# Four-layer graph network on one core: edge features summed inside attention in column groups of the array, and no weight scatters in the build stage

## The chip, the cores and the metric

One core of a Trainium2 chip runs the whole program in one launch. The metric is device time in microseconds, the median of the runs; lower is better. The kernel before takes 4741.62 us (3 runs, 4739.67 to 4746.57).

## What is computed

6250 nodes with 128 features, 206250 edges sorted by destination. Each layer takes h = relu(layernorm(x)) and adds its result to x:

```python
# layer 0: attention over incoming edges
e = sum(Q[receiver] * K[sender]) * scale;  w = exp(e - max per receiver)
x += h + (segment_sum(w * V[sender]) / segment_sum(w)) @ Wo
# layer 1: node and edge features
neigh = segment_sum(h[src] + edge_feat, dst)
x += leaky_relu((2 * h + neigh) @ W1 + b1) @ W2 + b2
# layer 2: sum over outgoing edges, two dense layers with batchnorm
# layer 3: weighted sum
x += segment_sum(h[src] * edge_weight, dst)
```

`edge_feat` is an input of 206250 rows of 512 bytes (`edge_attr_128`), in the order of the edges. Its sum over the edges of each node does not depend on any layer.

## The kernel before

The graph is turned into dense matrices over tiles of 128 nodes (49 tiles, `HI`). The program is a chain of stages with a barrier of all engines between them:

- **Setup and build** (`setup_stage`, `count_stage`): the edges are packed, and a matrix of edge counts (49 tiles of 1.6 MB, f16) is built by DVE's one-hot tiles and PE's matmuls and stored to DRAM as `edge_counts`. Meanwhile POOL clears the matrix of edge weights `dense_weights` (49 x 3.1 MB), waits for it, and begins to scatter.
- **Weight scatters** (`scatter_weights`, L403 before): 1612 indirect DMAs on POOL's queue, each adding 128 edge weights to single elements of `dense_weights`. They are needed by the last layer alone (`dense_weighted_stage`). Each stage issues a fixed number of them, from the table `SHARES`; scatter n waits until scatter n - 4 has landed. A stage ends when all engines are through, POOL's share included. Up to n0 nothing else needs POOL.
- **n0, t0, q**: normalisation, transposition and projection (stages of 10 to 40 us, as all others of such names: n, t, h, a, b, p, v, o, bn).
- **Attention** (`attention_stage`): for each of 49 tiles t and 13 chunks k (4 tiles of senders each), PE transposes the exponentials (L1110), multiplies the chunk before with h (L1121) and computes scores of tile t + 1, two chunks ahead (L1100). DVE masks the scores of t + 1 (L1183) and weighs the transposed exponentials with the counts (L1201). ScalarE takes exponentials (L1165), and in the last four chunks turns the transposed counts of tile t + 2 into masks (L1153). SP loads the counts of each tile twice: by a transposing DMA (L1081) for the masks, and plainly (L1085); it stores the result of a tile (L1089). All these are f32, and one f32 matmul shows as two MATMUL rows in the trace.
- **Layer 1** (`dense_in_stage`, d1 below, L762 to L845): for each tile PE does 49 matmuls of counts with h in three bf16 parts (L808), then 36 f32 matmuls of one-hot tiles with edge features (L815). DVE makes each one-hot tile (L841, node numbers against the key of each edge in `feature_keys`). ScalarE's queue loads 36 x 128 edge rows for a tile in four DMAs of 576 KB (L796), from the edge at which the tile starts (`value_load` of `starts`, L792). SP loads counts into two buffers (L785). DVE merges both sums (L827 to L831).
- **Layer 2** (`dense_out_stage`), **layer 3** (normalisation n3, `dense_weighted_stage`), and after each layer a `general_stage` that has one trip for graphs like this one.

Of the kernel before, what the change touches and what calls it, by code (L numbers as in the profile page):

```python
# [4 lines left out]
F32 = mybir.dt.float32  # L5
# [27 lines left out]
FEATURE_SLOTS = 36  # L33
ROWS_F = 3 * FEATURE_SLOTS
GROUPS_F = -(-HI // 3)
HOT_F = 16
# [62 lines left out]
def setup_stage(nc, c, io):  # L99
# [23 lines left out]
    with semaphores(nc, "s_") as sem:  # L123
# [7 lines left out]
        with nc.Block() as block:  # L131
# [66 lines left out]
            def _(dve):  # L198
# [49 lines left out]
                link(nc.vector.tensor_scalar(both[:, 4:8], starts, float(EDGES - FEATURE_SLOTS * P), None, ALU.min))  # L248
# [216 lines left out]
def tile_start(c, t):  # L465

    at = BLOCKS + t * PER_TILE
    return c.starts[0:1, at:at + 1]


def count_stage(nc, c):
# [21 lines left out]
    first_i, first_f, fq, term = (column[:, k:k + 1] for k in range(4))  # L493
    first_i = first_i.bitcast(I32)
# [18 lines left out]
    with semaphores(nc, "c_") as sem:  # L513
# [8 lines left out]
        with nc.Block() as block:  # L522
# [24 lines left out]
            def _(sp):  # L547
# [5 lines left out]
                for t in range(HI):  # L553
                    at = sp.value_load(tile_start(c, t), min_val=0, max_val=EDGES - FEATURE_SLOTS * P)
                    row = t % 3 * FEATURE_SLOTS
                    sp.dma_start(rows_f[row:row + FEATURE_SLOTS, t // 3 * P:(t // 3 + 1) * P],
                                 c.packed[bass.ds(at, FEATURE_SLOTS * P)].rearrange("(k e) -> k e", e=P)
                                 ).then_inc(features_loaded, 16)
                    sp.wait_ge(evacuated, PER_TILE * (t + 1))
                    sp.dma_start(c.counts[t], tiles[t % TILES_B]).then_inc(stored[t % TILES_B], 16)  # L560
# [4 lines left out]
            def _(dve):  # L565
# [53 lines left out]
                nc.vector.tensor_scalar(fq, first_f, float(FEATURE_SLOTS), float(P), ALU.is_ge, ALU.mult)  # L619
                link(nc.vector.tensor_scalar(term, first_f, float(2 * FEATURE_SLOTS), float(P), ALU.is_ge, ALU.mult))  # L620
                link(nc.vector.tensor_tensor(fq, fq, term, ALU.add))
                link(nc.vector.tensor_scalar(shift_f, shift_f, float(3 * P), fq, ALU.mult, ALU.add))
                dve.wait_ge(features_loaded, 16 * HI)
# [11 lines left out]
                nc.vector.scalar_tensor_tensor(out=inside_f, in0=off_f[0:ROWS_F, :], scalar=float(P), in1=inside_f,  # L635
# [126 lines left out]
def dense_in_stage(nc, c, edge_features):  # L762

    count_tiles = [c.ht[:, k * HI * P // 2:(k + 1) * HI * P // 2].bitcast(F16).rearrange("p (h d) -> p h d", d=P)
                   for k in range(2)]
    part = FEATURE_SLOTS // 4
    loads = [c.work[:, k * part * D:(k + 1) * part * D].rearrange("p (k f) -> p k f", f=D) for k in range(4)]
    hots = [c.work[:, 4 * part * D + k * P:4 * part * D + (k + 1) * P] for k in range(HOT_F)]
    rows3 = tile_view(c.rows2)
    sums = [c.small[:, 0:D], c.small[:, D:2 * D]]  # L770
    with semaphores(nc, "d1_") as sem:
        counts_loaded = [sem(f"counts_loaded{k}") for k in range(2)]
        features_loaded = [sem(f"features_loaded{k}") for k in range(4)]
        dense_done, hot_ready, hot_used = sem("dense_done"), sem("hot_ready"), sem("hot_used")
        dve_step, merged = sem("dve_step"), sem("merged")
        with nc.Block() as block:
# [4 lines left out]
            @block.sync  # L781
            def _(sp):
                for t in range(HI):
                    if t >= 2:
                        sp.wait_ge(dense_done, t - 1)  # L785
                    sp.dma_start(count_tiles[t % 2], c.counts[t].rearrange("p (h d) -> p h d", d=P)
                                 ).then_inc(counts_loaded[t % 2], 16)
# [799 lines left out]
```

## Time and profile before

| | us |
|---|---|
| median of 3 runs | 4741.62 |
| the profiled execution | 4743.46 |
| its span, from first to last instruction | 4741.7 |
| PE busy | 3689.5 |
| DVE busy | 2265.8 |
| POOL busy | 2620.0 |
| scatters (L403) | 1612, 1568 ns each in the mean |

A busy share averages over stages with different limits. As every stage ends in a barrier, the span is the sum of the stages, and each stage is as long as the engine in it that ends last. The profile lists instructions by line; a row of a timeline has the start, the length, the instruction and, in brackets, the idle time of the engine before it and what ended it.

### The profile page before, as it was taken

To read this page: it belongs to the slowest core of one execution; us is meant where nothing else is said; L and a number is where in the kernel's file an instruction comes from. 1 tells how busy PE (TensorE), PEld (TensorE's weight loads), DVE (VectorE), ACT (ScalarE), POOL (GpSimd) and SP (SyncE) were. 2 spreads that over 40 slices of the span, in tenths; PEclk is the share of its full clock that TensorE was granted. 3 is DMA by queue.
4 is the path that set the end of the run, shared out by engine and by line. 5 is a ranking of instruction groups with operands and counts; after the bars stand their busy time and mean duration, and the time that the engine had idled before them with its cause. 6 is when DMAs were issued, how large, how long until landed. Compare 5 with 4: busy or idle time off the path is not lost. (4 is left out here: it accounts for less than half of the span.)

```text
span 4741.7 us, 65780 instructions
## 1 busy us (share of the span) xinstructions
PE 3689.5 (78%) x25023; PEld 2827.1 (60%) x25023; DVE 2265.8 (48%) x6910; ACT 1142.6 (24%) x1394; POOL 2620.0 (55%) x1712
## 2 busy tenths in 40 slices
PE   4777740027999999999953999999738897289997
PEld 3555530014777777777742878788524453189997
DVE  7999970034666666666635656555441102400000
ACT  2555530014545555455513000000120000200000
POOL 2000148867887878788316888788378884600000
PEclk8999975558999999999976999999879998689998
DMA  7999952239676776767633999999459996277774
GB/s 283 406 407 403 401 174 0 0 62 200 116 134 113 130 121 119 132 112 133 118 102 79 254 246 250 252 244 253 99 86 167 166 167 111 24 320 293 292 296 165
DMA packets 1212083, 881.10 MB, mean 186 GB/s; under 512 B 870135, under 2 KB 1156570, under 8 KB 1186427
## 3 DMA queue, kind: packets, MB, share of 16 engines
q1 hardware_dynamic: 696098, 507.18, 38.3%
q0 software_dynamic: 259984, 163.39, 19.8%
q10 hardware_dynamic: 255688, 206.33, 14.1%
q8 instruction: 201, 3.29, 0.3%
q14 instruction: 112, 0.91, 0.1%
HBM read 445.68 MB, written 273.68 MB: 152 GB/s over the span
## 5 line engine op out<-in xcount | busy, mean ns | idle before, releaser
L403 POOL DMA_INDIRECT dense_weights<-edge_w,place x1612 | 2527.7, 1568 | 716.6 <-issue 438.1
L1201 DVE TENSOR_TENSOR arena<-ps,arena 128x512 f32<-128x512 f32 (+1 forms) x637 | 420.5, 660 | 474.2 <-PE ps L1110 471.5
L1100 PE MATMUL ps<-arena 128*128 128x512 f32 (+1 forms) x1274 | 613.3, 571 | 38.0 <-DVE maxima L1183 36.8
L1121 PE MATMUL ps<-arena 128*128 128x129 f32 x4802 | 632.6, 275 | 0.3 <-DVE arena L1201 0.3
L441 PE MATMUL ps<-arena 128*128 128x128 f32 x4802 | 538.7, 276 | 58.9 <-DMA arena<-dense_weights 58.9
L1121 PEld LDWEIGHTS ps<-arena 128*128 128x128 f32 x4802 | 582.4, 191 | 1.6 <-issue 0.5
L441 PEld LDWEIGHTS ps<-arena 128*128 128x128 f32 x4802 | 538.5, 193 | 59.1 <-DMA arena<-dense_weights 59.1
L679 PE MATMUL ps<-arena 128*128 128x294 f16 (+5 forms) x2744 | 442.6, 299 | 152.9 <-DVE arena L613 151.6
L841 DVE TENSOR_SCALAR arena<-node_numbers,feature_keys 128x128 f32<-128x128 f32 x1764 | 395.2, 317 | 253.7 <-PE ps L815 247.4
L887 PE MATMUL ps<-arena 128*128 128x384 bf16 x2401 | 425.8, 333 | 115.7 <-DMA arena<-edge_counts 89.6
L679 PEld LDWEIGHTS ps<-arena 128*128 128x128 f16 x2744 | 316.9, 144 | 278.3 <-issue 131.1
L1110 PEld LDWEIGHTS ps<-ident,arena 128*128 128x128 f32 x2401 | 298.6, 141 | 279.8 <-issue 261.0
L613 DVE TENSOR_SCALAR arena<-arena 128x392 f16<-128x392 f16 (+3 forms) x1960 | 460.1, 311 | 0.0
L1165 ACT ACTIVATE arena<-arena,shift 128x512 f32<-128x512 f32 (+1 forms) x637 | 393.1, 683 | 254.3 <-DVE shift L1190 254.3
L808 PE MATMUL ps<-arena 128*128 128x384 bf16 x2401 | 400.3, 327 | 69.6 <-DMA arena<-edge_counts 69.6
L1183 DVE CUSTOM_DVE_ANT_0 arena<-ps,arena 128x512 f32<-128x512 f32 (+1 forms) x637 | 413.6, 650 | 58.0 <-ACT arena L1153 54.2
L887 PEld LDWEIGHTS ps<-arena 128*128 128x128 f16 x2401 | 227.1, 99 | 314.2 <-DMA arena<-edge_counts 140.2
L1153 ACT ACTIVATE arena<-arena,far_col 128x1536 bf16<-128x1536 f16 x196 | 311.2, 1590 | 416.4 <-DMA arena<-edge_counts 383.0
L815 PEld LDWEIGHTS ps<-arena 128*128 128x128 f32 x3528 | 400.3, 192 | 3.2
L815 PE MATMUL ps<-arena 128*128 128x128 f32 x3528 | 401.8, 275 | 0.0
L714 ACT ACTIVATE arena<-ps 128x784 f16<-128x784 f32 x392 | 322.9, 824 | 271.6 <-PE ps L679 268.8
L320 PE MATMUL ps<-ident,arena 128*128 128x128 f32 x350 | 61.3, 331 | 416.7 <-PEq L75 412.6
(245 smaller groups left out, 1982.7 us busy)
## 6 DMA issues: line engine op xcount, KB each, us to landing
dense_weights<-arena POOLq DMA_DIRECT2D x49, 3136.0 KB, 36.8
arena<-edge_counts SPq DMA_DIRECT2D x98, 1568.0 KB
arena<-in_edge_attr_dram ACTq DMA_DIRECT2D x196, 576.0 KB
arena<-dense_weights SPq DMA_DIRECT2D x25, 3136.0 KB
edge_counts<-arena SPq DMA_DIRECT2D x49, 1568.0 KB, 11.1
arena<-dense_weights ACTq DMA_DIRECT2D x24, 3136.0 KB
dense_weights<-edge_w,place POOLq DMA_INDIRECT x1612
h_table<-arena SPq DMA_DIRECT2D x16, 640.0 KB
```

What stands on the lines that cost most here:

```text
L403: nc.gpsimd.indirect_dma_start(c.dense_weights[:, :], bass.IndirectOffsetOnAxis(ap=c.place[:, j:j + 1], axis=0), c.weight[:, j:j + 1], Non ...
L441: last = nc.tensor.matmul(c.psum[t % 2][:, 0:D], ring[t % depth][:, h * P:(h + 1) * P], rows3[:, h, :], start=(h == 0), stop=(h == HI - 1))
L613: nc.vector.tensor_scalar(hot[n % HOT][:, 0:HI * WIDTH[k]], pattern[:, start_of[k]:start_of[k + 1]], hi_keys[:, q, k, b:b + 1], None, ALU. ...
L679: last = nc.tensor.matmul(banks[b % 3][:, d0:d1, 0:HI], low, spread[:, d0 - FIRST_D[k]:d1 - FIRST_D[k], :], start=(k == opens[e]), stop=(k ...
L808: last = nc.tensor.matmul(dense[:, 0:3 * D], count_tiles[t % 2][:, h, :], c.h_parts[:, h, :, :], start=(h == 0), stop=(h == HI - 1))
L815: last = nc.tensor.matmul(feats[:, 0:D], hots[m % HOT_F], loads[k // part][:, k % part, :], start=(k == 0), stop=(k == FEATURE_SLOTS - 1)) ...
L841: nc.vector.tensor_scalar(hots[m % HOT_F], c.node_f[:, :], c.feature_keys[:, col:col + 1], None, ALU.is_equal).then_inc(hot_ready, 1)
L887: last = nc.tensor.matmul(c.psum[k % 8][:, 0:3 * D], ring[n % depth][:, q, :], c.h_parts[:, t, :, :], start=(t == 0), stop=(t == HI - 1))
L1100: nc.tensor.matmul(ps_score[n % 3][:, 0:m * P], queries[:, t * P:(t + 1) * P], c.ht[:, a * P:(a + m) * P], start=True, stop=True).then_inc ...
L1121: last = nc.tensor.matmul(ps_sum[t % 2][:, 0:D + 1], turned[n % 4][:, q, :], h_rows[:, a + q, :], start=(a + q == 0), stop=(a + q == HI - 1))
L1183: nc.vector.tensor_tensor_reduce(out=score[:, a * P:(a + m) * P], in0=ps_score[n % 3][:, 0:m * P], in1=c.mask_tiles[t % 2][:, a:a + m, :]. ...
L1201: nc.vector.tensor_tensor(turned[n % 4][:, 0:m, :], ps_turn[n % 3][:, 0:m * P].rearrange("p (h d) -> p h d", d=P), c.count_tiles[t % 2][:, ...
```

## The change

1. **No scatters in the build.** The table that shares out the 1612 scatters is written anew: build 180 to 0, attention 643 to 830, d1 ("in") 390 to 215, layer 2 ("out") 240 to 250, n3 14 to 133, and the 21 other small stages from 145 to 184 in all.
2. **Edge features are summed in attention.** The 128 nodes of a tile are taken as 4 spans of 32. Each span reads its own 10 x 128 edge rows from where its edges start; span i's one-hot tile has 32 columns and its sum goes to partitions 32 i to 32 i + 31 of PSUM, a column group of the array. A tile has 5 steps of 2 slots x 4 spans = 8 f32 matmuls (40 a tile, each with 128 moving columns). Slots rise from 36 to 40 for each tile.
3. ScalarE's queue loads each step with 4 DMAs of 128 KB, each with its own `value_load`, into one of two buffers; it issues step m + 2 after it has waited for PE to be through with step m.
4. DVE makes the 8 one-hot tiles of a step in one instruction, and copies a tile's sum out of PSUM; SP stores it to `feature_sums`.
5. In d1 the 36 matmuls, the 36 one-hot tiles and the feature loads are gone. `feature_sums` (3.2 MB) is loaded at once. Counts go through four buffers in place of two, and PSUM through four banks.
6. In the build, SP loads the keys by span: 4 DMAs of 10 x 128 edges a tile in place of one of 36 x 128.

```diff
-SHARES = {"build": 180, "n0": 14, "t0": 4, "q": 5, "attention": 643, "a0": 4, "v": 5, "o": 5, "b0": 4, "n1": 14, "h1": 8,
-          "in": 390, "a1": 4, "p1": 5, "p2": 5, "b1": 4, "n2": 14, "h2": 8, "out": 240, "a2": 4, "p3": 5, "bn1": 12, "p4": 5,
-          "bn2": 12, "b2": 4, "n3": 14}
+SHARES = {"build": 0, "n0": 16, "t0": 5, "q": 7, "attention": 830, "a0": 5, "v": 7, "o": 7, "b0": 5, "n1": 17, "h1": 11,
+          "in": 215, "a1": 5, "p1": 7, "p2": 7, "b1": 5, "n2": 17, "h2": 11, "out": 250, "a2": 5, "p3": 7, "bn1": 14, "p4": 7,
+          "bn2": 14, "b2": 5, "n3": 133}
...
+def span_start(c, eng, t, i):
+
+    at = BLOCKS + t * PER_TILE + i * (SPAN // BLOCK)
+    return eng.value_load(c.starts[0:1, at:at + 1], min_val=0, max_val=EDGES - SPAN_SLOTS * P)
...
 # dense_in_stage, tensor
-                    for k in range(FEATURE_SLOTS):
-                        if k % part == 0:
-                            pe.wait_ge(features_loaded[k // part], 16 * (t + 1))
-                        pe.wait_ge(hot_ready, m + 1)
-                        last = nc.tensor.matmul(feats[:, 0:D], hots[m % HOT_F], loads[k // part][:, k % part, :],
-                                                start=(k == 0), stop=(k == FEATURE_SLOTS - 1)).then_inc(hot_used, 1)
-                        m += 1
...
 # attention_stage
+        step_at = {2: 0, 4: 1, 7: 2, 9: 3, 11: 4}
+        feature_sum = [ps_sum[(k + 1) % 2][:, 256:256 + D] for k in range(2)]
...
+                def sum_features(t, j):
+                    m = STEPS * t + j
+                    pe.wait_ge(edges_matched, m + 1)
+                    pe.wait_ge(features_loaded[m % 2], 16 * SPANS * (m // 2 + 1))
+                    for k in range(STEP_SLOTS):
+                        for i in range(SPANS):
+                            spot = (i * STEP_SLOTS + k) * SPAN
+                            last = nc.tensor.matmul(feature_sum[t % 2][i * SPAN:(i + 1) * SPAN, :], edge_hot[m % 2][:, spot:spot + SPAN],
+                                                    feature_rows[m % 2][:, i, k, :], start=(j == 0 and k == 0),
+                                                    stop=(j == STEPS - 1 and k == STEP_SLOTS - 1))
+                    last.then_inc(features_used, 1)
...
+                        if k in step_at:
+                            sum_features(t, step_at[k])
...
+                def load_features(m):
+                    t, j = divmod(m, STEPS)
+                    for i in range(SPANS):
+                        at = span_start(c, act, t, i)
+                        act.dma_start(feature_rows[m % 2][:, i, :, :],
+                                      c.edge_features[bass.ds(at + j * STEP_SLOTS * P, STEP_SLOTS * P), :]
+                                      .rearrange("(k e) f -> e k f", e=P)).then_inc(features_loaded[m % 2], 16)
+
+                load_at = {1: -1, 5: 0, 7: 1, 10: 2, 12: 3}
+                load_features(0)
+                load_features(1)
...
+                        if k in load_at:
+                            m = STEPS * t + load_at[k]
+                            if 0 <= m and m + 2 < STEPS * HI:
+                                act.wait_ge(features_used, m + 1)
+                                load_features(m + 2)
...
+                def match_edges(t, j):
+                    m = STEPS * t + j
+                    if m >= 2:
+                        dve.wait_ge(features_used, m - 1)
+                    nc.vector.tensor_tensor(
+                        edge_hot[m % 2].rearrange("p (i k d) -> p i k d", i=SPANS, d=SPAN),
+                        c.node_f[:, 0:SPAN].unsqueeze(1).unsqueeze(1).to_broadcast([P, SPANS, STEP_SLOTS, SPAN]),
+                        keys4[:, t, :, j * STEP_SLOTS:(j + 1) * STEP_SLOTS].unsqueeze(3).to_broadcast([P, SPANS, STEP_SLOTS, SPAN]),
+                        ALU.is_equal).then_inc(edges_matched, 1)
```

Where the instructions stand: first POOL's queue from the build to attention, before and now (L403 and L407 are the scatter, L94 and L98 the clearing of the weight matrix, L1071 and L1056 the entry to attention).

```order
L94 DMA dense_weights<-arena 128x8x784 x49
L92 DMA dense_weights<-arena 16x1x49
L403 DMA dense_weights<-edge_w,place 67108864x1 x180
L522 UNCONDITIONAL_BRANCH
...
L1071 UNCONDITIONAL_BRANCH
L403 DMA dense_weights<-edge_w,place 67108864x1 x643
```

```order
L98 DMA dense_weights<-arena 128x8x784 x49
L96 DMA dense_weights<-arena 16x1x49
L526 UNCONDITIONAL_BRANCH
...
L1056 UNCONDITIONAL_BRANCH
L407 DMA dense_weights<-edge_w,place 67108864x1 x830
```

The 180 scatters behind the clearing are gone from the build stage, and attention has 187 more.

Second, ScalarE in attention, first tile: masks (L1153, now L1155), exponentials (L1165, now L1178), and in the changed kernel the loads of edge rows (L1161) with the register loads of their addresses (L472).

```order
L1165 ACTIVATE arena<-arena,shift 128x512 x10
L1153 ACTIVATE arena<-arena,far_col 128x1536
L1165 ACTIVATE arena<-arena,shift 128x512
...
L1165 ACTIVATE arena<-arena,shift 128x128
L1153 ACTIVATE arena<-arena,far_col 128x1664
```

```order
L1178 ACTIVATE arena<-arena,shift 128x512 x6
L472 TENSOR_LOAD starts
L472 ISA x2
L1161 ISA
L1161 DMA arena<-in_edge_attr_dram 128x2x128
...
L1178 ACTIVATE arena<-arena,shift 128x512 x2
L472 TENSOR_LOAD starts
L472 ISA x2
L1161 ISA
L1161 DMA feature_rows<-in_edge_attr_dram 128x2x128
```

Ten exponentials in a row are now broken by two rounds of four loads each; a tile has five such rounds, 20 loads.

Third, PE in attention (L1110, now L1098: transposes; L1121, now L1109: sums; L1100, now L1088: scores; L1120: the new matmuls of a step).

```order
L1110 MATMUL ps<-ident,arena 128x128 x4
L1121 MATMUL ps<-arena 128x129 x4
L1100 MATMUL ps<-arena 128x512
L1110 MATMUL ps<-ident,arena 128x128 x4
L1121 MATMUL ps<-arena 128x129 x4
```

```order
L1098 MATMUL ps<-ident,arena 128x128 x4
L1109 MATMUL ps<-arena 128x129 x4
L1088 MATMUL ps<-arena 128x512
L1120 MATMUL ps<-arena,small 32x128 x8
L1098 MATMUL ps<-ident,arena 128x128 x4
```

After five of the thirteen chunks PE does eight matmuls with 32 output partitions before it turns the next chunk.

## Rows read from the trace of the kernel before

**Rows 1.** the page: busy time of the engines, and DMA share in 40 slices.
```profile
PE 3689.5 (78%) x25023; PEld 2827.1 (60%) x25023; DVE 2265.8 (48%) x6910; ACT 1142.6 (24%) x1394; POOL 2620.0 (55%) x1712
...
DMA  7999952239676776767633999999459996277774
```

**Rows 2.** windows of six stages: length, busy us by engine, TensorE clock, DMA share, GB/s.
```profile
0.00:678.80 678.80, 464.31 (x2862) 330.65 (x2862) 652.31 (x2326) 330.52 (x407) 99.98 (x98) 0.95 0.92 362
...
678.80:993.80 315.00, 0.00 (x0) 0.00 (x0) 0.00 (x0) 0.00 (x0) 259.00 (x168) 0.50 0.21 0
...
1062.50:2425.30 1362.80, 1321.74 (x8477) 1010.45 (x8477) 824.86 (x2107) 679.14 (x834) 995.06 (x643) 0.99 0.69 126
...
2588.10:3383.60 795.50, 786.24 (x5929) 632.10 (x5929) 464.44 (x1960) 0.00 (x0) 606.77 (x390) 0.99 0.95 246
...
3512.50:3999.60 487.10, 425.76 (x2401) 227.10 (x2401) 55.97 (x147) 0.00 (x0) 370.54 (x240) 0.96 0.99 163
...
4114.00:4153.50 39.50, 0.00 (x0) 0.00 (x0) 28.77 (x18) 6.68 (x6) 26.14 (x14) 0.51 0.43 81
```

**Rows 3.** timeline of POOL, build stage: start, length, instruction [idle before].
```profile
900.11 1.55 POOL L403 DMA_INDIRECT dense_weights<-edge_w,place  x1 [0.30 <-issue]
901.96 1.55 POOL L403 DMA_INDIRECT dense_weights<-edge_w,place  x1 [0.31 <-issue]
```

**Rows 4.** timeline of DVE, its last instruction of the build stage.
```profile
678.37 0.14 DVE L650 TENSOR_SCALAR tiles_i<-bad 128x1 int32<-128x1 f32 x1
```

**Rows 5.** groups of the page, TensorE in the stage of layer 1.
```profile
L815 PE MATMUL ps<-arena 128*128 128x128 f32 x3528 | 401.8, 275 | 0.0
...
L808 PE MATMUL ps<-arena 128*128 128x384 bf16 x2401 | 400.3, 327 | 69.6 <-DMA arena<-edge_counts 69.6
```

**Rows 6.** timeline of PE in attention, first scores of two tiles in a row.
```profile
1570.55 1.88 PE L1100 MATMUL ps<-arena 128*128 128x512 f32 x4
...
1597.45 1.88 PE L1100 MATMUL ps<-arena 128*128 128x512 f32 x4
```

**Rows 7.** timelines of POOL and SP in attention.
```profile
1063.39 1.55 POOL L403 DMA_INDIRECT dense_weights<-edge_w,place  x1 [5.48 <-POOLq L75]
...
1577.68 1.55 POOL L403 DMA_INDIRECT dense_weights<-edge_w,place  x1 [1.34 <-DMA dense_weights<-edge_w,place]
...
2308.43 1.55 POOL L403 DMA_INDIRECT dense_weights<-edge_w,place  x1 [1.29 <-DMA dense_weights<-edge_w,place]
...
1571.96 10.84 SPq L1081 DMA_TRANSPOSE arena<-edge_counts  x1
```

**Rows 8.** timeline of POOL, stage of layer 1: first and last scatter.
```profile
2588.97 1.55 POOL L403 DMA_INDIRECT dense_weights<-edge_w,place  x1 [3.10 <-POOLq L75]
...
3336.11 1.55 POOL L403 DMA_INDIRECT dense_weights<-edge_w,place  x1 [0.30 <-issue]
```

**Rows 9.** timelines of DVE and POOL, last normalisation (n3).
```profile
4121.38 7.10 DVE L354 TENSOR_TENSOR arena<-arena,stat_a 128x1280 f32<-128x1280 f32 x5
...
4124.60 2.50 POOL L403 DMA_INDIRECT dense_weights<-edge_w,place  x1 [0.30 <-issue]
...
4142.37 2.50 POOL L403 DMA_INDIRECT dense_weights<-edge_w,place  x1 [0.30 <-issue]
```

**Rows 10.** timeline of POOL, last scatter of stage h1.
```profile
2584.33 1.55 POOL L403 DMA_INDIRECT dense_weights<-edge_w,place  x1 [0.30 <-issue]
```

**Rows 11.** lines 792 and 796 (ScalarE's queue) and 554 (SP's): ns min/median/max.
```profile
L792 ACTq TENSOR_LOAD <-starts x49: 281/290/301, 2588.3 to 3350.1; - x49
...
L796 ACTq DMA_DIRECT2D arena<-in_edge_attr_dram x196: 379/462/5172, 2589.0 to 3365.3; - x196
...
L554 SPq TENSOR_LOAD <-starts x49: 457/751/1102, 54.0 to 648.1; - x49
```

**Rows 12.** ScalarE's DMA queue, 2600 to 3300 us: packets, MB, share.
```profile
q10 hardware_dynamic: 205133, 103.60, 54.5%
```

More of the change, by code:

```diff
@@ L32 @@
 TILES_B = 3
-FEATURE_SLOTS = 36
+SPAN = 32
+SPANS = P // SPAN
+SPAN_SLOTS = 10
+STEP_SLOTS = 2
+STEPS = SPAN_SLOTS // STEP_SLOTS
+FEATURE_SLOTS = SPANS * SPAN_SLOTS
 ROWS_F = 3 * FEATURE_SLOTS
 GROUPS_F = -(-HI // 3)
-HOT_F = 16
 ROW = 1612
@@ L492, in count_stage @@
     column = take(64)
-    first_i, first_f, fq, term = (column[:, k:k + 1] for k in range(4))
-    first_i = first_i.bitcast(I32)
+    first_i, first_f, fq, q_i = (column[:, k:k + 1] for k in range(4))
+    first_i, q_i = first_i.bitcast(I32), q_i.bitcast(I32)
     counts, flags = column[:, 12:14], column[:, 16:20]
@@ L759, in _, with dense_in_stage @@
                                             ALU.subtract).then_inc(rest_two, 1)
[L762 to L768, printed above, removed]
+def dense_in_stage(nc, c):
+    tile_cols = HI * P // 2
+    depth = 4
+    count_tiles = [x.bitcast(F16).rearrange("p (h d) -> p h d", d=P)
+                   for x in (c.ht[:, 0:tile_cols], c.ht[:, tile_cols:2 * tile_cols],
+                             c.pair[:, HI * 3 * D // 2:HI * 3 * D // 2 + tile_cols], c.work[:, 2 * tile_cols:3 * tile_cols])]
+    features = c.work[:, 0:HI * D].rearrange("p (t f) -> p t f", f=D)
     rows3 = tile_view(c.rows2)
@@ L783, in _ @@
                 for t in range(HI):
[L784 to L787, printed above, removed]
+                    if t >= depth:
+                        sp.wait_ge(dense_done, t - depth + 1)
+                    sp.dma_start(count_tiles[t % depth], c.counts[t].rearrange("p (h d) -> p h d", d=P)
+                                 ).then_inc(counts_loaded[t % depth], 16)
@@ L1069, in attention_stage @@
         ps_sum = [c.psum[6 + k] for k in range(2)]
+        features_loaded = [sem(f"features_loaded{k}") for k in range(2)]
+        features_used, edges_matched = sem("features_used"), sem("edges_matched")
+        features_out, features_stored = sem("features_out"), sem("features_stored")
+        feature_rows = [x.rearrange("p (i k f) -> p i k f", i=SPANS, f=D) for x in c.feature_pair]
+        step_cols = SPANS * STEP_SLOTS * SPAN
+        edge_hot = [c.small[:, k * step_cols:(k + 1) * step_cols] for k in range(2)]
+        feature_out = c.small[:, 2 * step_cols:2 * step_cols + D]
+        step_at = {2: 0, 4: 1, 7: 2, 9: 3, 11: 4}
+        feature_sum = [ps_sum[(k + 1) % 2][:, 256:256 + D] for k in range(2)]
         with nc.Block() as block:
```

86 lines of the change are left out of this document (38 added, 48 removed).

## The prediction

> **What bounds the kernel now.** I read the page first: PE is busy for 78% of the span, POOL for 55%, and neither says much, as the stages have different limits [rows 1]. Every stage ends in a barrier, so I read windows by stage next, and in each ask which engine ends last [rows 2].
>
> - Build: in 0 to 678.8 us DVE is busy for 652.31; its last instruction starts at 678.37 [rows 4]. From 678.8 to 993.8 only POOL works, on scatters [rows 2].
> - Attention (1362.8 us): PE is busy for 1321.74 and starts a tile every 1597.45 - 1570.55 = 26.90 us without a gap [rows 2, 6]; 49 x 26.9 = 1318, and about 45 us are start and end. POOL's 643 scatters begin at 1063.39, the last at 2308.43 [rows 7]: (2308.43 - 1063.39) / 642 = 1.939 us each, done 115 us before the stage.
> - d1 (795.5 us): PE again, 786.24 us busy, half of it dense matmuls (400.3) and half feature matmuls (401.8) [rows 2, 5]. POOL's 390 scatters at (3336.11 - 2588.97) / 389 = 1.921 us [rows 8] are done 46 us before.
> - Layer 2 is held by loads and PE: 240 scatters at 1.85 us are 444 of its 487.1 us [rows 2, 3].
>
> With nothing beside them, scatters start every 901.96 - 900.11 = 1.85 us [rows 3]: 1.55 us of POOL's work and 0.30 of issue. That is a floor of the whole program: 1612 x 1.85 = 2982 us on POOL's queue, behind the clearing of the weight matrix. The change takes work from PE and leaves POOL's queue full, so I ask of each new stage whether POOL or the others end it.
>
> **The change part by part**, against the profiled span, 4741.7 us (the execution took 4743.46 by its own time, the median is 4741.62: all within 0.04%).
>
> 1. *No scatters in the build.* The stage ends with DVE at 678.8: 993.8 - 678.8 less a rest of 1 us = **-314**. SP's 196 loads of keys instead of 49, at some 0.75 us for the register load [rows 11] and 0.5 for the rest, are 5 us a tile, under tiles of 12 us (SP only waits there): nothing; without that cover it would be 147 x 1.3 = 190 us.
>
> 2. *d1.* PE keeps 400.3 us, plus 6.5 until the first counts are there and 2 for the last merge: 409. POOL needs 215 x 1.85 to 1.92 = 398 to 413. I take 410: **-385**. The loads of counts (1.6 MB a tile of 8.2 us, some 195 GB/s) stay under the 246 GB/s of the stage before [rows 2], with four buffers.
>
> 3. *n3.* 133 scatters instead of 14. The 14th starts at 4142.37, the stage ends 11 us later [rows 9, 2]. 119 more x 1.85 = 220, less 8 us of that rest: **+212**. Nothing covers them; all other engines wait.
>
> 4. *Small stages.* 39 more scatters, 72 us of POOL; most fit into the end of their stage. Where they don't: in h1 the last scatter ends at 2585.9 and the stage at 2587.8 [rows 10], so three more cost 3.6 us; the same in h2, and about 1.8 in five others. **+16** (0 to 72). Layer 2: 250 x 1.85 = 463, under 487: nothing.
>
> 5. *Attention, POOL.* 830 scatters, or 16.94 for each tile. 16.94 x 1.85 = 31.4 us a tile. To this comes what holds scatters up:
>    - While SP's transposing load runs, scatters wait for the landing of the fourth before them, as at 1577.68 [rows 7]. This is the 0.087 us by which 1.939 exceeds 1.852: 13.9 x 0.087 = 1.2 us a tile, and stays.
>    - Loads of edge rows beside them: d1 has the same loads and 1.921, 0.07 us more each with 8.3 scatters a tile: 0.6 us for 2.36 MB. I take 0.6; ends 0 and 1.2, and if the transposing load takes longer for them, 1.2 more.
>    - The one-hot instruction (128 x 256, two inputs in SBUF, 5 a tile). Such an instruction costs 7.10 / 5 = 1.42 us for 1280 columns [rows 9], so 0.28 to 0.4 us here. While those ran, scatters took 2.50 us instead of 1.55 [rows 9]; three of them, 2.5 us in 7.1. I take 1.4 x 0.35 = 0.5 us; ends 0 and 1.4. The Trainium skill, "SBUF — State Buffer", section "Who interferes with whom", says that a VectorE instruction with two SBUF inputs contends with a GpSimd one that reads SBUF, and that the later fully blocks. By that rule each of the five could stop a scatter for its whole length, 1.4 us a tile or 69 in all instead of my 25; the rows of n3 agree that it slows them.
>
>    Sum: 31.4 + 1.2 + 0.6 + 0.5 = 33.7 us a tile, 1.99 us a scatter, 830 x 1.99 = 1652, with ends of the stage **1653** (1597 with the first hold-up alone; 31.4 + 2.4 + 1.2 + 1.4 = 36.4 us a tile, 1785, with all upper ends). So attention is **+290**.
>
> 6. *Attention, the others, which must stay under 33.7 us a tile.*
>    - PE: 26.9 plus 40 f32 matmuls. Each of the old 36 took 401.8 us / 1764 = 0.228 us [rows 5], so 9.1 us if they run one after another: 36.0. If four column groups run at once, a quarter: 2.3, so 29.2 us. No row shows column groups. I take a value between, 31 to 32.
>    - ScalarE: engine work 679.14 / 49 = 13.9 us [rows 2]. New in its queue are 20 loads. One is 0.29 (register load) + 0.25 (checks, address) + 0.38 to 0.46 (DMA) [rows 11] + some gaps: 1.1 us, 22 us a tile. The queue runs ahead of the engine, so 22 lie beside 13.9; behind each round of four (4.4 us) stand exponentials for which PE waits, and there are 2.5 us per chunk: short waits, no more.
>    - Landing: a step's 0.5 MB has four or more chunks (10 us) from issue to use. Of the 16 engines' time, loads like these take 54.5% of 700 us for 103.6 MB [rows 12], so 128.5 MB take 473 us; with 0.69 x 1362.8 = 940 now and some 60 for the scatters, 1473 of 1653 us, 89%. d1 ran at 0.95 [rows 2].
>    - DVE: 824.86 / 49 = 16.8 us plus 2.5: far off.
>
> Sum: 4741.7 - 314 - 385 + 212 + 16 + 290 = 4560.7, **4561 us**. The work taken out is 400 us of PE's; as much as POOL's queue allows is gained.
>
> **The rivals.**
>
> *A. Column groups run one after another.* PE's tile is then 36.0 us, attention 49 x 36.0 + 45 = 1809 instead of 1653: **4717 us**. For it: every f32 matmul of 128 moving columns in this trace costs 0.22 us whatever surrounds it, and none has shown a discount. Against it: each group writes other partitions, and operands do not depend on each other. The Trainium skill, "TensorEngine Tiling (Array Packing)", section "Key Properties", says that tiles work in parallel, and that a change of the tiling mode drains the engine. By the first, PE's term would be the 2.3 us; the second speaks against this change, which switches ten times a tile. No row here can show either.
>
> *B. ScalarE's queue becomes the bound (slower).* It carries 20 rounds of register load and DMA in line with the exponentials. Its place: behind `features_used` and behind loads that cannot be issued because the ring is full. For it: the same register load on SP's queue took 0.75 us, not 0.29, under traffic, and a DMA issue in d1 up to 5.2 us [rows 11]; attention has transposing loads for 11 us a tile [rows 7]. At 2.0 us a round (0.75 + 0.25 + 1.0) the queue alone needs 40 us a tile: 49 x 40 + 45 = 2005 and **4913 us**. It decides from 33.7 us a tile on, and the kernel gets slower than before above (1362.8 + 471 - 45) / 49 = 36.5 us, that is 1.8 us a round. If the register load waited until the engine is empty, 22 + 13.9 = 35.9 us: 4713, still faster. Against it: medians in d1 are 0.29 and 0.46 with DMA at 0.95, and these DMAs are a quarter as large as those.
>
> *C. The gain does not show, as POOL's work only moves.* The 314 us saved in the build are 180 scatters, and all are issued later. If the upper ends of POOL's hold-ups hold (36.4 us a tile), attention takes 1785 and the total is **4693 us**. For it: loads, transposes and scatters share 16 engines at 89% and more. Against it: d1, at 0.95, loses 0.07 us a scatter.
>
> **How the numbers follow.** The forecast, POOL bounding attention at 31.4 + 1.2 to 3.5 us a tile, has a chance of 0.57, and 4505 to 4640 us; A 0.14, C 0.12, B 0.17, of which 0.13 above 4751. 8 in 10 of this lie between **4500 and 4760**. A measurement of this kernel can tell about 0.2%, 9.5 us, from no change. Faster by more: 0.57 + 0.14 + 0.12 less 0.01 of A that ends within it = 0.82; slower 0.13, of B; within 0.2% the rest of B and that 0.01: 0.05.
>
> **What the profile after would show.** Build ends at about 679 us. The first scatter is in n0. In attention the scatters run without a break to the end of the stage, 1.99 us apart, and PE shows idle time in each tile: right. If PE has none and tiles are 36 us apart, A. If POOL ends long before the stage and ScalarE's queue has issues of 1 us and more or PE waits for loads of edge rows, B. d1 takes 410 us, n3 251, with 133 scatters at 1.85. The time is wrong if tiles of attention are over 36.5 us apart, or if d1 stays above 450.

## The result, and the profile after

The changed kernel takes 4666.93 us (median of 4 runs, 4664.44 to 4673.67), the kernel before 4743.67 beside it (4 runs): a ratio of 0.984 [0.982, 0.986]. The sign was forecast and the range holds it, but 180 us were forecast (3.8%), and 77 came (1.6%). The profiled span is 4662.7 us, 102 more than the forecast sum.

The page of the changed kernel, its busy line and POOL's slices (they answer to [rows 1]), and its row for the scatters:

```profile
PE 3491.2 (75%) x25415; PEld 2514.7 (54%) x25415; DVE 1968.1 (42%) x5440; ACT 1164.3 (25%) x1395; POOL 2620.1 (56%) x1712
...
POOL 2000017777777777777784677867888578700000
...
L407 POOL DMA_INDIRECT dense_weights<-edge_w,place x1612 | 2526.4, 1567 | 806.2 <-issue 409.5
```

PE has given up 198 us and POOL's busy time is unchanged; its slices show it at 7 to 8 tenths through attention, and what tells is the idle time ahead of its scatters, 806 us. The windows of the stages, columns as in [rows 2]: build, attention, the part of attention after PE's last instruction, d1, layer 2 and n3.

```profile
0.00:680.80 680.80, 465.18 (x2862) 331.16 (x2862) 652.31 (x2326) 331.02 (x407) 76.97 (x85) 0.94 0.91 361
752.20:2445.20 1693.00, 1506.79 (x12397) 1087.43 (x12397) 918.21 (x2401) 700.30 (x834) 1289.12 (x830) 0.95 0.94 180
2350.60:2441.20 90.60, 0.00 (x1) 0.00 (x0) 0.93 (x4) 0.00 (x0) 75.86 (x49) 0.51 0.22 2
2623.80:3064.60 440.80, 393.13 (x2401) 235.79 (x2401) 73.08 (x196) 0.01 (x1) 333.90 (x215) 0.95 0.67 187
3209.80:3692.30 482.50, 429.42 (x2401) 230.20 (x2401) 56.72 (x147) 0.00 (x0) 385.99 (x250) 0.95 0.99 164
3821.90:4074.90 253.00, 0.00 (x0) 0.00 (x0) 28.64 (x18) 6.69 (x6) 209.79 (x133) 0.50 0.25 13
```

Read against the forecast's steps:

| | forecast | measured | miss |
|---|---|---|---|
| build ends | about 679 | 680.8 | 1 |
| attention | 1653 | 1693.0 | +40 |
| d1 | 410 | 440.8 | +31 |
| n3 | 251 | 253.0 | +2 |
| small stages | +16 | +47.5 | +31 |
| layer 2 | 0 | -4 | -4 |

In attention PE is done at 2350.6, and for 91 us more POOL scatters alone, 49 of them at 90.6 / 49 = 1.85 us. So POOL bounds the stage, as forecast. But over all 830 the pitch is 2.035 us (first at 752.9, last ending at 2441.2) where 1.99 was forecast, and in d1 it is 2.020. The waits of POOL's queue in 900 to 2300, in the form engine, line, what was waited for: total, times, longest.

```profile
POOL dense_weights L407 <- DMA dense_weights<-edge_w,place: 196.3, 193, 2.8
POOL dense_weights L407 <- issue: 148.5, 487, 0.3
```

487 scatters start 0.3 us after the last; 193 wait for the landing of an earlier scatter, 196.3 / 193 = 1.02 us in the mean, of which 0.30 is the gap that every scatter has. A piece of POOL's timeline shows two such waits in attention:

```profile
1515.33 1.55 POOL L407 DMA_INDIRECT dense_weights<-edge_w,place  x1 [0.30 <-issue]
1517.94 1.55 POOL L407 DMA_INDIRECT dense_weights<-edge_w,place  x1 [1.06 <-DMA dense_weights<-edge_w,place]
1519.79 1.55 POOL L407 DMA_INDIRECT dense_weights<-edge_w,place  x1 [0.30 <-issue]
...
1525.45 1.55 POOL L407 DMA_INDIRECT dense_weights<-edge_w,place  x1 [0.40 <-DMA dense_weights<-edge_w,place]
```

The instruction itself takes 1.55 us as ever. What is late is the landing of the fourth scatter before.

How late a landing is can be read from the semaphore on which the queue waits: each scatter raises it sixteen times, and the last of them is its landing. A scatter that had to wait starts 0.27 us after it. With nothing beside them scatters land 1.4 us after their instruction ends. In attention before it is 2.3 us in the median and 6.4 at the ninth decile; after, while PE works, 4.7 and 7.5. Four in flight cover 4 x 1.85 - 1.55 - 0.27 = 5.6 us. A quarter of the landings were later than that before, and 44% are now. The tail lies around that line, which is why small changes in traffic move the pitch. (The expectations below use an earlier estimate, from the order of the queue's packets: 1.1 us with nothing beside, and 3.0 and 6.6 after. It comes out lower.)

Rivals A and B are settled by rows of the trace. One step of column groups in PE's timeline:

```profile
1500.55 0.64 PE L1120 MATMUL ps<-feature_rows,small 128*32 128x128 f32 x16
1501.12 0.42 PEld L1098 LDWEIGHTS ps<-ident,arena 128*128 128x128 f32 x4 [0.20 <-issue]
1501.12 0.66 PE L1098 MATMUL ps<-ident,arena 128*128 128x128 f32 x4
```

Eight f32 matmuls (16 rows) take 1501.12 - 1500.55 = 0.57 us. One after another, at 0.228 us each, they would take 1.82. The groups run at once, and it is not that narrower weights made each matmul cheaper: taken singly, the 16 rows start in fours, the four within 0.02 us and the next four 0.11 us later, where d1 before has one row every 0.11 us. The Trainium skill, "TensorEngine Tiling (Array Packing)", section "Key Properties", says tiles work in parallel and a switch of mode drains the engine; the first agrees with the 0.57 us. For the second, the trace shows only small gaps around a step, about 0.1 us each. PE's tile is 31.1 us, in the 31 to 32 taken. That was luck, as the value was set between the two cases: the steps themselves cost 5 x 0.57 = 2.9 us a tile, near the 2.3 of the case that is true, and the rest of the 4.2 that a tile has gained is gaps around the steps and short waits.

ScalarE's loads and the one-hot instruction, from the groups by line (duration in ns: least, median, most):

```profile
L1161 ACTq DMA_DIRECT2D arena<-in_edge_attr_dram x492: 379/379/16773, 786.1 to 2345.2; - x164
...
L1161 ACTq DMA_DIRECT2D feature_rows<-in_edge_attr_dram x488: 379/379/890, 807.4 to 2340.8; - x163
```

```profile
L1243 DVE TENSOR_TENSOR small<-node_numbers,feature_keys x245: 413/420/491, 833.9 to 2346.7; 128x256 f32<-128x256 f32 x123
```

A load is issued in 0.38 us in the median under full traffic, and a round takes 1.1 us, as forecast; B as it was put is dead. The one-hot takes 0.42 us where 0.28 to 0.4 was taken.

The longest issue, 16.8 us, shows a cost that was overlooked. It is the first of the stage. ScalarE's queue issues two steps of edge rows ahead of its first masks, so those masks start 59 us after the stage does (811.2 against 752.2), where they started 33 us after it before (1095.5 against 1062.8), and PE cannot go on without them. PE's start and end of the stage are thus some 75 us and not the 45 of step 6. Under POOL's queue this costs nothing. What held that issue is not shown.

One sign that the forecast named for its own case did not come: PE shows no idle time in each tile, but is busy for 1377 of the 1400 us from 900 to 2300 (its row stands below). Nothing couples PE to the scatters before the barrier, so that what it has to spare shows as the 91 us at the end.

### The profile page after: what moved, and what is told of

Same layout as the page of the kernel before. It is cut to its first block and busy times, and to the rows that moved or that the text cites. A ratio compares the mean times of both kernels' runs of the same rounds, so it can differ in the third digit from the quotient of the medians.

```text
span 4662.7 us, 71220 instructions
## 1 busy us (share of the span) xinstructions
PE 3491.2 (75%) x25415; PEld 2514.7 (54%) x25415; DVE 1968.1 (42%) x5440; ACT 1164.3 (25%) x1395; POOL 2620.1 (56%) x1712
## 5 line engine op out<-in xcount | busy, mean ns | idle before, releaser
L407 POOL DMA_INDIRECT dense_weights<-edge_w,place x1612 | 2526.4, 1567 | 806.2 <-issue 409.5
L445 PE MATMUL ps<-arena 128*128 128x128 f32 x4802 | 538.4, 276 | 273.7 <-DMA arena<-dense_weights 273.7
L445 PEld LDWEIGHTS ps<-arena 128*128 128x128 f32 x4802 | 538.3, 193 | 273.9 <-DMA arena<-dense_weights 273.9
L1088 PE MATMUL ps<-arena 128*128 128x512 f32 (+1 forms) x1274 | 613.5, 571 | 65.1 <-DVE maxima L1201 62.9
L1109 PE MATMUL ps<-arena 128*128 128x129 f32 x4802 | 633.9, 275 | 0.3 <-DVE arena L1219 0.3
L1178 ACT ACTIVATE arena<-arena,shift 128x512 f32<-128x512 f32 (+1 forms) x637 | 410.1, 688 | 768.0 <-DVE maxima L1201 661.7
L1109 PEld LDWEIGHTS ps<-arena 128*128 128x128 f32 x4802 | 586.2, 192 | 0.5 <-issue 0.5
L684 PEld LDWEIGHTS ps<-arena 128*128 128x128 f16 x2744 | 316.8, 144 | 278.1 <-issue 132.6
L1098 PEld LDWEIGHTS ps<-ident,arena 128*128 128x128 f32 x2401 | 280.1, 141 | 243.7 <-issue 184.8
L863 PEld LDWEIGHTS ps<-arena 128*128 128x128 f16 x2401 | 230.2, 100 | 315.9 <-DMA arena<-edge_counts 135.0
L1098 PE MATMUL ps<-ident,arena 128*128 128x128 f32 x2401 | 382.1, 279 | 8.9 <-ACT arena L1178 8.5
L805 PEld LDWEIGHTS ps<-arena 128*128 128x128 f16 x2401 | 235.8, 98 | 234.6 <-DMA arena<-edge_counts 77.6
L98 POOL DMA_DIRECT2D dense_weights<-arena x49 | 56.9, 1161 | 515.3 <-DMA dense_weights<-arena 515.3
L1155 ACT ACTIVATE arena<-arena,far_col 128x1536 bf16<-128x1536 f16 x196 | 311.1, 1590 | 127.8 <-DMA arena<-edge_counts 67.2
L453 DVE SCALAR_TENSOR_TENSOR arena<-ps,good,arena 128x128 f32<-128x128 f32 x49 | 17.2, 351 | 763.4 <-PE ps L445 763.4
```

The lines of the kernel that those rows point to most:

```text
L407: nc.gpsimd.indirect_dma_start(c.dense_weights[:, :], bass.IndirectOffsetOnAxis(ap=c.place[:, j:j + 1], axis=0), c.weight[:, j:j + 1], Non ...
L445: last = nc.tensor.matmul(c.psum[t % 2][:, 0:D], ring[t % depth][:, h * P:(h + 1) * P], rows3[:, h, :], start=(h == 0), stop=(h == HI - 1))
L684: last = nc.tensor.matmul(banks[b % 3][:, d0:d1, 0:HI], low, spread[:, d0 - FIRST_D[k]:d1 - FIRST_D[k], :], start=(k == opens[e]), stop=(k ...
L805: last = nc.tensor.matmul(dense[:, 0:3 * D], count_tiles[t % depth][:, h, :], c.h_parts[:, h, :, :], start=(h == 0), stop=(h == HI - 1))
L863: last = nc.tensor.matmul(c.psum[k % 8][:, 0:3 * D], ring[n % depth][:, q, :], c.h_parts[:, t, :, :], start=(t == 0), stop=(t == HI - 1))
L1088: nc.tensor.matmul(ps_score[n % 3][:, 0:m * P], queries[:, t * P:(t + 1) * P], c.ht[:, a * P:(a + m) * P], start=True, stop=True).then_inc ...
```

## The experiments

Two theories stood for the missing time. **T1**: a scatter's landing gets late beside any traffic, and with four in flight POOL's queue feels it. **T2**: the rows of 12,544 bytes in the loads of counts are what scatters wait behind. A third, **T3**: the DMA engines are simply full. Where nothing else is said, a kernel is the change with one edit. Pitches are from the first to the last scatter of a stage.

### More scatters in flight

```diff
-PIECES = 4
+PIECES = 13
```

> The change with 13 scatters in flight instead of 4 (PIECES = 13, 124 scatters each). T1 (the hold-ups are waits for the landing of the fourth scatter before; only the latency is long): they go, pitch 1.85 to 1.87 us everywhere; attention then ends with TensorE's chain, at about 1600 instead of 1693 us, d1 with the matmuls at 408 to 415 instead of 441, n3 about 250; time 4525 to 4555 us. Theory T3 (the DMA engines have no room left while transposes, features and scatters run together, so that a deeper queue only moves the wait): pitch above 1.98 us in attention, attention over 1650, time over 4620 us.

(`PIECES` sets also how the edges are dealt out to scatters: neighbours in the queue take their 128 edges from 13 parts of the list in place of 4. The instruction takes 1.55 us in both.)

Measured: 4537.38 us (4533.55 to 4541.16), ratio to before 0.956 [0.954, 0.957]. The pitch is 1.856 us in attention and in d1, attention takes 1602 us and ends with PE's chain, d1 401. The same waits in 900 to 2200, and the window 900 to 2300:

```profile
POOL dense_weights L407 <- issue: 213.9, 701, 0.3
```

```profile
900.00:2300.00 1400.00, 1380.19 (x11398) 996.95 (x11398) 843.95 (x2207) 643.81 (x768) 1163.60 (x751) 1.00 1.02 194
```

No wait for a landing is left, with 751 scatters in the window. The change had 680 there, at the same 193 to 194 GB/s and a DMA share of 1.00 to 1.02:

```profile
900.00:2300.00 1400.00, 1377.37 (x11377) 995.33 (x11369) 842.24 (x2204) 642.26 (x765) 1055.71 (x680) 1.00 1.00 193
```

So T3 is out: engines shown as full took 10% more scatters. The landings are no earlier, 5.4 us after the instruction's end in the median and 7.4 at the ninth decile; thirteen in flight merely cover them. T1 holds, and this one number is worth 130 us.

### Fewer scatters in flight

```diff
-PIECES = 4
+PIECES = 2
```

> The change with 2 scatters in flight instead of 4. T1 gives sizes: in the change's trace a scatter alone lands about 1.1 us after its instruction ends, beside attention's traffic at 3.0 us in the median and 6.6 us at the ninth tenth. With two in flight the queue waits for every landing beyond 0.5 us or so: estimated from these, 2.9 to 3.2 us a scatter while TensorE's chain runs and 1.86 behind it. Attention: about 525 scatters in 1600 us, the other 305 in 570, so 2170 us instead of 1693; d1: 121 scatters in 400 us, 94 in 176, so 580 instead of 441. n3 and out stay at 1.85. Time about 5290 us (5150 to 5400). If the number in flight isn't what counts (T3), time 4660 to 4720.

Measured: 5336.47 us (2 runs), ratio 1.124 [1.122, 1.126]. In the window 900 to 2300 471 scatters start, 1400 / 471 = 2.97 us each; behind PE's end 276 in 510 us, 1.85.

```profile
900.00:2300.00 1400.00, 1392.69 (x11527) 1006.83 (x11527) 851.03 (x2227) 646.13 (x774) 730.70 (x471) 1.00 0.94 195
2350.00:2860.00 510.00, 0.00 (x0) 0.00 (x0) 0.00 (x0) 0.00 (x0) 426.12 (x276) 0.50 0.22 0
```

Attention takes 2113 us (2170 expected), d1 605 (580). In d1 a scatter beside the loads takes 3.75 us (107 in 399 us), where the expectation has 3.3. Layer 2 missed it, with 2.17 us a scatter and not 1.85: landings there come 2.4 us after the instruction's end, which two in flight (2 x 1.85 - 1.55 - 0.27 = 1.9 us) do not cover and four do. So the landing times give the sign in every stage, and the size in attention.

### Counts in shorter rows

```diff
-sp.dma_start(c.count_tiles[t % 2], ...)
+for u in range(7):
+    sp.dma_start(c.count_tiles[t % 2][:, 7 * u:7 * u + 7, :], ...)
 # the same in dense_in_stage
```

> The change with each load of a counts tile, in attention and in d1, as seven loads of seven columns (1792 bytes a row and load instead of 12544); the bytes are the same. Theory T2 (a scatter waits behind the long rows of counts in the DMA engines' queues): the scatters of d1 come down from 2.020 to at most 1.92 us, d1 from 441 to 415 us; those of attention from 2.035 to about 1.95, attention from 1693 to about 1625 us; the time from 4667 to about 4575 us. Theory T1 (any traffic ahead of a scatter makes its landing late, and four in flight don't cover it): row length matters little, both pitches within 0.02 us of the change's, time 4655 to 4680 us, a little more from six further issues a tile on SyncE's queue.

Measured: 4617.87 us (4603.99 to 4620.66), ratio 0.972 [0.970, 0.974], between the two theories, since the stages differ. In d1 the pitch falls from 2.020 to 1.870 and the stage from 441 to 410: T2 is right there. In attention it falls from 2.035 to 2.011 only. The waits of POOL in 2640 to 3000 (d1), first of the change, then of this kernel:

```profile
POOL dense_weights L407 <- DMA dense_weights<-edge_w,place: 43.3, 39, 4.3
POOL dense_weights L407 <- issue: 42.6, 140, 0.3
```

```profile
POOL dense_weights L407 <- issue: 59.4, 195, 0.3
```

39 waits of 1.1 us (43.3 / 39), one for each 9 us, about a tile of counts, are gone, though the same bytes are loaded. The ninth decile of the landing in d1 falls from 6.2 to 4.5 us, under the 5.6 that four in flight cover; the median stays (2.9 and 3.0). The edit changes the number of loads with the length of the rows, and no run separates the two. The Trainium skill, "DMA: Bandwidth & Descriptors", section "Queues, rings and completion order", says that a DMA engine takes turns between its queues, a packet of many descriptors at a time. By that a small element of a scatter would wait for a packet of long rows, and d1's rows agree. No run here shows the turns themselves.

### Without feature loads, and without transposing loads

Two kernels leave work out. In the first the edge features are loaded for two steps only, in the second the masks are loaded for two tiles only; the instructions on all compute engines and the plain loads of counts stay. The first leaves most edge features out of the sums, the second uses masks of an earlier tile; both serve for their times alone.

```diff
 def load_features(m):
+    if m >= 2:
+        return
```

> The change with the loads of edge features left out of attention after the first two steps (979 of 981... steps reuse what the two buffers hold), so most edge features are not summed rightly; matmuls, counts, transposing loads and scatters stay. If the feature loads are what is new in the hold-ups (T3 or T1): scatters of attention fall from 2.035 to the 1.94 us of the kernel before, attention from 1693 to about 1645, time 4620 us; d1 stays at 441. If counts rows (T2) or the one-hot instruction hold the scatters up: pitch 2.02 to 2.035, time 4655 to 4670 us.

```diff
-if t < HI:
+if t < 2:
     sp.dma_start_transpose(c.mask_tiles[t % 2], c.counts[t])...
```

> The change with the transposing loads of counts in attention left out after the first two tiles (47 of 49 tiles use masks of an earlier tile, so attention is not computed rightly); feature loads, counts loads and all scatters stay. Without feature loads the pitch was 1.921, so transposes alone cost 0.07 us a scatter; features add 0.11. Theory S (each kind of traffic holds scatters up by itself): pitch 1.853 + 0.11 = 1.965, attention about 1636 us, time about 4610 us. Theory I (features cost only because they stretch the transposing load, whose 256-byte packets are what scatters wait behind): pitch 1.85 to 1.88, attention then ends with TensorE's chain at 1600 or a little under, time 4555 to 4575 us.

(There are 245 steps, of which 243 load nothing in the first kernel; the expectation counts them wrongly. It also has 1645 us for attention at 1.94 us a scatter, where 830 x 1.94 is 1610; that is most of the 40 us by which its 4620 is missed.) Measured: 4579.70 us (4579.00 to 4583.11, ratio 0.965 [0.963, 0.967]) and 4575.03 us (4567.10 to 4576.27, 0.963 [0.961, 0.965]). The pitch in attention is 1.921 and 1.916. POOL's waits for landings in 900 to 2300, first without features, then without transposes:

```profile
POOL dense_weights L407 <- DMA dense_weights<-edge_w,place: 78.8, 98, 2.2
```

```profile
POOL dense_weights L407 <- DMA dense_weights<-edge_w,place: 57.5, 48, 2.8
```

Over the floor of 1.853 us either kind without the other costs 0.07 us a scatter (0.068 and 0.063), both together 0.182. (The plain loads of counts are in all three figures, so neither kind stands quite alone, and what the kinds have of their own is less.) Theory S (adding, 1.965 without transposes) and theory I (features cost only by stretching the transposes, 1.85 to 1.88) both miss the pitch of 1.916, though 4575.03 us lies at the end of I's 4555 to 4575: features cost something without transposes, and with them more than the sum. That fits T1, where only the tail beyond 5.6 us costs: without features 18% of the landings lie beyond it, without transposes 9%, with both 44% (ninth deciles 6.1, 5.4 and 7.5 us).

The one-hot instruction costs the scatters next to nothing. With 13 in flight, where no wait for a landing is left, the pitch with it is 1.856, and 1.853 in the kernel before, which has none. And of the change's scatters, 61 start while a one-hot runs: they take 1.62 us in the mean and 1.79 at most, 4.3 us in all or 0.09 a tile. 196 others have a one-hot start beside them later, and take 1.55 like the rest.

### The two halves of the change alone

The kernel before with the new `SHARES` (scatters moved, features not):

```diff
 # kernel before
-SHARES = {"build": 180, ... "attention": 643, ... "in": 390, ... "out": 240, ... "n3": 14}
+SHARES = {"build": 0, ... "attention": 830, ... "in": 215, ... "out": 250, ... "n3": 133}
```

> The kernel before with the change's shares of scatters only; edge features are still summed in d1, 36 matmuls a tile. Build 680 instead of 994 (-314), n3 +212, small stages +47, d1 stays with TensorE at 795. Attention has 830 scatters beside transposing loads and counts but without loads of edge features and one-hot instructions: at 1.94 us each (the pitch of the kernel before, if the features make the difference) it takes 1645 us, and the time is about 4970 us; at 2.035 (if the scatters' own density or the transposes do) 1693 and about 5018 us. Either way slower than before: the two halves of the change need each other.

And the change with the old `SHARES` (features moved, scatters not), the same lines the other way round:

> The change with the shares of scatters of the kernel before (180 in the build, 643 in attention, 390 in d1, 14 in n3): edge features are summed in attention, but no scatter is moved. Build ends at 994 again (+314 against the change), n3 is 39 us again (-212), the small stages lose 47. Attention has only 643 scatters and ends with TensorE's chain, at about 1600 us. In d1 390 scatters follow each other beside dense loads: at the change's 2.020 us that is 788 and the stage about 795 us, as long as it was before although TensorE has half the work. Sum 4741.7 + 237 - 0 - 4 = 4975 us. Rival: scatters in d1 come faster again when features don't matter (1.90 us, 750 us), time about 4930 us. Either way slower than the kernel before: moved features alone don't pay.

Measured: 4931.34 us (4927.43 to 4931.55), ratio 1.038 [1.037, 1.040], and 4960.91 us (4958.98 to 4966.00), ratio 1.045 [1.043, 1.047]. Each half alone is slower than the kernel before, by 184 and 212 us; together they are faster. In the first, scatters in attention come at 1.923 us and end at 2346.6, long after PE (2109). The 4970 us expected are missed by 39, again because 830 x 1.94 is 1610 and not 1645. In the second, d1 takes 766 us although PE needs 393. Its 390 scatters, beside PE's loads and after them:

```profile
2850.00:3230.00 380.00, 380.00 (x2341) 228.78 (x2339) 71.59 (x192) 0.00 (x0) 291.85 (x188) 1.00 0.72 201
3240.00:3590.00 350.00, 0.00 (x0) 0.00 (x0) 0.00 (x0) 0.00 (x0) 292.77 (x189) 0.50 0.23 0
```

380 / 188 = 2.02 us and 350 / 189 = 1.85. I had put 2.02 on all 390, hence 4975. The hold-up belongs to the loads, not to the scatters: 188 x 0.17 = 32 us over some 46 loads of counts, 0.7 us a load.

### The kernel before with 13 in flight

Of the kernel before, `PIECES` from 4 to 13.

> The kernel before with 13 scatters in flight instead of 4. Its attention and d1 end with TensorE, 115 and 46 us after POOL's last scatter, so if the hold-ups are only waits of POOL's queue, freeing them gives nothing: time 4735 to 4750 us, with POOL's last scatter of attention at about 2255 instead of 2310. Rival: a deeper queue helps by itself (or hurts the loads of others), then the time moves by more than 10 us.

Measured: 4747.63 us (4744.96 to 4751.73), ratio 1.000 [0.999, 1.001]. POOL's last scatter of attention ends at 2256.1 instead of 2310.0, and nothing follows from it. The wait that costs the change 130 us cost the kernel before nothing.

### 13 in flight and shares to match

```diff
-"attention": 830, ... "in": 215, ... "out": 250, ... "n3": 133
+"attention": 860, ... "in": 213, ... "out": 258, ... "n3": 97
+PIECES = 13
```

> The change with 13 in flight and shares cut to the stages' new lengths: attention 860 (from 830), d1 213 (215), out 258 (250), n3 97 (133), small stages as in the change. With 13 in flight POOL was done 60 us before attention's end, room for 30 scatters at 1.856; out has 20 us of room, 8 scatters. n3 loses 36 x 1.88 = 68 us. Expected 4537 - 68 = 4470 us (4460 to 4485), ratio 0.942. If denser scatters push back the loads on which TensorE's or ScalarE's chain waits, attention goes over 1610 or out over 490, and the time stays above 4490 us.

Measured: **4477.58 us** (4472.05 to 4479.79), ratio 0.943 [0.941, 0.944], the fastest kernel of this study. Attention, d1, layer 2 and n3:

```profile
748.30:2350.40 1602.10, 1506.96 (x12397) 1086.89 (x12397) 918.05 (x2401) 700.36 (x834) 1335.26 (x860) 0.98 0.99 190
...
2533.10:2934.50 401.40, 392.40 (x2401) 235.48 (x2401) 73.15 (x196) 0.00 (x0) 330.53 (x213) 0.99 0.75 205
3079.10:3567.80 488.70, 431.67 (x2401) 227.25 (x2401) 56.77 (x147) 0.00 (x0) 398.29 (x258) 0.95 1.03 162
3697.00:3885.00 188.00, 0.00 (x0) 0.00 (x0) 28.77 (x18) 6.69 (x6) 154.16 (x97) 0.50 0.28 17
```

POOL's last scatter ends at 2346.3, PE at 2345.4, the stage at 2350.4: both engines end together now. PE could be done earlier here, as it loses 26 us at the start of attention to the loads that stand ahead of the first masks; what moving them would give was not tried. Two more kernels start from this one (the expectations call it the last run of the second set). The first:

```diff
-"n0": 16, "t0": 5, "q": 7, ... "n3": 97
+"n0": 14, "t0": 4, "q": 5, ... "n3": 136   # all 21 small stages as in the kernel before
```

> The kernel of the last run of the second set (13 in flight, attention 860, in 213, out 258) with the 39 scatters that the change added to the small stages put into n3 instead (136 instead of 97). If the small stages have only some 24 us of room in all, as the traces of before and after say (47.5 us longer for 72 us of scatters), they get 47 us shorter and n3 39 x 1.88 = 73 us longer: time 4478 + 26 = 4504 us. If they had room for most of the 39, as the prediction took it (16 us), the time would be 4478 + 57 = 4535 us.

Measured: 4499.93 us (4496.69 to 4504.66), ratio 0.948 [0.946, 0.949]: 22 us more, 26 expected, 57 by the forecast's price. The small stages have room for about 24 of the 72 us.

The second, with the edit of the counts loads in seven pieces on top:

> The kernel of the last run of the second set with the counts loads also in seven pieces. If both remedies work on the same wait, the second gives nothing once 13 scatters are in flight: time within 5 us of 4478. If shorter rows also speed up the loads that TensorE waits for in attention, the time falls by 10 us or more; if SyncE's six further issues a tile hold up the transposing load, it rises by as much.

Measured: 4496.52 us (4490.15 to 4501.83), ratio 0.947 [0.945, 0.949]: slower by 19 us. Nothing is left for the shorter rows to give, and they have a price. Attention is 13 us longer, with PE's chain. PE's waits in 900 to 2300, first with plain loads, then with loads in seven pieces:

```profile
PE ps L1120 <- DMA feature_rows<-in_edge_attr_dram: 9.5, 15, 1.4
PE ps L1120 <- DMA arena<-in_edge_attr_dram: 6.2, 9, 1.7
PE ps L1098 <- ACT arena L1178: 4.1, 8, 0.9
```

```profile
PE ps L1124 <- DMA arena<-in_edge_attr_dram: 12.3, 14, 1.5
PE ps L1124 <- DMA feature_rows<-in_edge_attr_dram: 11.8, 13, 2.2
PE ps L1102 <- ACT arena L1182: 9.9, 18, 1.2
```

19.8 us have become 34.0, most of it waits for edge rows. In d1 PE begins 14 us after the first scatter instead of 6, since the first tile of counts is seven loads.

## Why the prediction was right in sign and off in size

- **Build, n3, layer 2** came as worked out (680.8 for 679, 253 for 251, -4 for 0).
- **PE, ScalarE and DVE in attention stay under POOL.** Right, with the column groups at 0.57 us a step and 1.1 us a round of loads. A and B fell with them. The 31 to 32 us for PE's tile were a guess between two cases that came true, and the 45 us of start and end were some 75. That POOL's queue bounds the new stages was right too.
- **Step 5, "I take 0.6" for the loads of edge rows.** This failed. They cost (2.035 - 1.921) x 16.94 = 1.9 us a tile. Its upper ends (1.2, and 1.2 more if the transposing load takes longer) held it. The price came from d1, as a mean per scatter in a stage without transposing loads, and was added to theirs. It was not even the price of edge rows: d1 has none of them now and holds scatters up by 0.168 us each where it was 0.069, and shorter rows of counts take that away. And the waits do not add, as the two kernels without one kind of load show. "1.2 for the transposes" was right (1.921: 1.15 us, with plain counts and one-hots in it). The 0.5 for the one-hot was 0.1. The Trainium skill, "SBUF — State Buffer", section "Who interferes with whom", has it that of two such instructions the one that comes first holds the other up. The trace agrees: only scatters that start while a one-hot runs are longer. What was wrong was to let each of the five stop a scatter for its whole length (the end of 1.4 us), as only 61 scatters in the stage start while a one-hot runs, and the longest of these lost 0.24 us. Sum: 31.4 + 1.15 + 1.9 = 34.5 us a tile, the 1693 measured.
- **Step 2, "POOL needs 215 x 1.85 to 1.92".** This failed by 31 us. The hold-up comes per load of counts (0.6 us before, if all of it is put on them: 390 x 0.069 = 27 us for some 46 loads), and when PE's half of the work goes, loads follow each other twice as fast while the number of scatters falls. Taken per load, 49 x 0.6 to 0.7 = 29 to 34 us on 398 gives 427 to 432; 441 was measured, of which 6 are the rest behind the last scatter.
- **Step 4, "most fit into the end of their stage".** This failed by 31 us. In the trace after, the next stage's first scatter follows the last of nearly every small stage by 3 us, the least there is. In the trace before those gaps go up to 9.8 us, and what they have over the gaps of the trace after is some 27 us in all, which I had not added up stage by stage; that was about all the room there was. The run with the small stages as before bears the size out.
- **Rival C** named the right mechanism, with its upper ends: 4693, and 4667 came. But it looked for the time in attention alone, and 62 of the 102 missing us lay in d1 and in the small stages.

What remains open: why the landings are late in attention, where shorter rows of counts help little. The packets of 256 and 512 bytes of transposing and feature loads together are what differs; the row size of either was not varied.

## What to carry to other kernels

When a change turns a covered queue into the bound, price its waits anew: they cost nothing before, so nobody had set its depth. Price a hold-up per event that causes it and look at the tail of its landing times against what the number in flight covers; do not multiply a mean per instruction into a stage with other traffic. And add up the room of small stages one by one, from the gaps.

## What the runs showed of the hardware

- A DMA share of 1.00 to 1.02 says that packets are always under way, not that the engines are full: 751 scatters instead of 680 fitted into the same 1400 us.
- Beside loads of counts, transposing loads or loads of edge rows cost the scatters 0.07 us each, and both together 0.18.
- A scatter that starts while a VectorE instruction with two inputs in SBUF runs can be longer: up to 1.79 us beside the one-hot (0.42 us) and 2.50 in n3 beside instructions of 1.42 us. One that had started before the one-hot takes its 1.55 us.
- The same bytes of counts in one load with rows of 12,544 bytes or in seven with rows of 1,792 give 2.020 or 1.870 us a scatter in d1.
- Column groups of 32 ran eight f32 matmuls of 128 columns in 0.57 us, against 1.82 one after another.
